# Channel sums of a product and of its square formed beside the product stage; the finishing stage reads its scales from a table

## The chip, the cores and the metric

The kernel runs on one core of a Trainium2 chip. Times are microseconds of device time, a median over executions. The engines are named as in the profile: PE (TensorE matmuls, with PEld for its weight loads), DVE (VectorE), ACT (ScalarE), POOL (GpSimd) and SP (SyncE, which here only starts DMAs). Each runs its own instructions in order, and they meet at semaphores.

## The reference

The input `x` is an image of 384 x 384 positions with 128 channels. One layer is computed, in two halves:

```python
# first half, on x normalised over its channels (twice, the second time with a gain and a shift)
left  = mask * (x @ Wl + bl) * sigmoid(x @ Wgl + bgl)
right = mask * (x @ Wr + br) * sigmoid(x @ Wgr + bgr)
gate  = sigmoid(x @ Wg + bg)
out = einsum('bikc,bjkc->bijc', left, right)      # 128 products of 384 x 384 matrices, one for each channel
out = layernorm(out, cg, cb)                      # over the 128 channels of each position
x = x + (out @ Wo + bo) * gate
# second half: tokens = positions; 64 experts each take their 8 best tokens
logits = layernorm(x) @ gate_w.T + gate_b         # softmax over the tokens, top 8 for each expert
# gather, two expert layers with a gelu between, scatter-add
```

The layer norm over channels of `out` needs, for each of the 147,456 positions, a sum of the 128 channels' products and a sum of their squares.

## The kernel before, in words

Five functions follow each other, and a barrier of all engines stands between them.

`prepare` folds norms and biases into weights. `project` walks over the 384 rows of the image, computes left and right with their gates and writes them to a scratch in HBM, ordered by channel. On the way it keeps a scale and a shift for each position, `x_scale` and `x_shift` (128 x 1152 numbers each), in SBUF until the end.

`multiply` walks over the 128 channels. For a channel it holds a left and a right matrix as 128 x 1152 tiles, which came with SP's loads into `raw`. ACT copies each into `hi` (L582, a rounded form), DVE computes `lo = raw - hi` (L614), and PE forms the product from three terms, hi hi, hi lo and lo hi, in 27 matmuls of 384 columns (L646 to L650), nine for each of three row blocks `r`. The row blocks lie in three PSUM banks; ACT copies block 0 to `prod` (L587), DVE copies blocks 1 and 2 (L623), and ACT starts the store of the 576 KB to HBM (L592). `hi`, `lo`, `prod` and the PSUM banks have two copies each, so that channel `ch` waits for what channel `ch - 2` has used: the copies to `prod` wait for the store of `ch - 2` to land. POOL has nothing to do here.

`finish_rows` walks over 192 pairs of rows. Its engines have their own step functions, written out by hand, in which each stage runs for a pair some steps earlier or later: with `TURN = 2`, `RECORD = 2`, `NORM1 = 4` and so on. In step `pair`, the parts that matter here are:

- PE turns the tokens of `pair + 2` (L806) and the product of `pair + 2` (L814, six transposes, only for the statistics), forms the gate (L821) and multiplies the product by `wo_c` (L828, to `ps_y`), turns the normalised result of `pair - 5` (L836) and forms the logits (L843).
- DVE scales `ps_y` by the product's 1/std and adds the bias (L953, six instructions), applies the gate (L961), records the statistics of `x1` (L936) and of the turned product (L942, six instructions each), divides half of `x1` by its std (L728), and once in four pairs searches the eight largest logits (L970, L979) and copies what it found to `cand_v` and `cand_i` (L974, L981).
- POOL adds the branch to the input (L775, twice), divides the other half of `x1` (L728), and turns the statistics of both kinds into scales in `half_scale` (L294 to L302): five small operations and a power, on 128 x 12 numbers, six for `x1` and six for the product.
- ACT normalises the input (L870, six instructions), copies turned tiles out of PSUM (L878, L888), takes the tanh of the gate (L883) and the exponentials of the logits (L905).

`experts` does the second half for the tokens found.

Of the kernel before, what the change touches and what calls it, by code (L numbers as in the profile page):

```python
# [4 lines left out]
F32 = mybir.dt.float32  # L5
# [70 lines left out]
def steps(eng, step, count, body, lead, first=1):  # L76
# [7 lines left out]
    for n in range((whole - 1) * body, (whole + 1) * body):  # L84
        step(Step(n // body, n % body, body, count))


def mk_metaformer(nc, x, mask, ln_g, ln_b, Wl, bl, Wr, br, Wgl, bgl, Wgr, bgr, cg, cb, Wo, bo, Wg, bg,
# [3 lines left out]
    prod_d = nc.dram_tensor("product_scratch", [C, N, N], F32).ap()  # L92

# [15 lines left out]
    with ExitStack() as keep:  # L109
# [7 lines left out]
        x_scale = sb("x_scale", [P, N, T])  # L117
        x_shift = sb("x_shift", [P, N, T])
        with ExitStack() as early:
            sb, _, _ = tensors(early)  # L120
            w_hi = sb("w_hi", [C, 4 * C], F32R)
# [5 lines left out]
            project(nc, tensors, x_rows, sides_d, ident, w_hi, w_lo, mask_T, x_scale, x_shift)  # L127
        multiply(nc, tensors, sides_d, prod_d)
        sb, _, _ = tensors(keep)
        cand_v = sb("cand_v", [P, NG, K])  # L130
# [4 lines left out]
                    x_scale, x_shift, cand_v, cand_i, exp_sum, w1_a, weight1)  # L135
        experts(nc, tensors, out_tokens, ident, x_scale, x_shift, cand_v, cand_i, exp_sum, w1_a, weight1,
# [169 lines left out]
def project(nc, tensors, x_rows, sides_d, ident, w_hi, w_lo, mask_T, x_scale, x_shift):  # L306
# [4 lines left out]
    with ExitStack() as stack:  # L311
# [24 lines left out]
        stored = [sem(f"p1_stored{n}") for n in range(2)]  # L336
        block = stack.enter_context(nc.Block())

        @block.sync
        def _(sp):  # L340
# [33 lines left out]
            for piece in range(2 * T):  # L374
                store(NB - 1, (NB - 1) % 2, piece)
            for buf in range(2):
                sp.wait_ge(stored[buf], 16 * 2 * T * (NB // 2))

# [50 lines left out]
        def _(pool):  # L429
            pool.wait_ge(half_set, 1)  # L430

            def scales(row):
# [16 lines left out]
                pool.tensor_copy(x_scale[:, bass.ds(row.number(), 2), :], s[:, 3].rearrange("p (r t) -> p r t", t=T))  # L449
                pool.tensor_copy(x_shift[:, bass.ds(row.number(), 2), :], s[:, 5].rearrange("p (r t) -> p r t", t=T))  # L450
# [77 lines left out]
def multiply(nc, tensors, sides_d, prod_d):  # L528

    RT = N // P  # L530
    U = 2
    with ExitStack() as stack:  # L532
# [4 lines left out]
        prod = sb("prod", [P, U, RT, N])  # L537
# [7 lines left out]
        stored = [sem(f"p2_stored{n}") for n in range(U)]  # L545
# [27 lines left out]
        def _(act):  # L573
            def upper(ch):
                if ch.k == 0:
# [5 lines left out]
                for side in range(2):  # L581
                    act.activation(hi[ch.k][:, side].rearrange("p t (i z) -> p (t i) z", z=2), part(ch, side), ACT.Copy).then_inc(hi_done, 1)  # L582

            def copy(ch):
                act.wait_ge(summed, ch.number(1, RT))
                after(act, stored[ch.k], ch.group(U) * 16)
                act.activation(prod[:, ch.k, 0, :], ps[ch.k * RT][:], ACT.Copy).then_inc(copied_a, 1)  # L587

            def store(ch):
                act.wait_ge(copied_a, ch.number(1))  # L590
                act.wait_ge(copied_v, ch.number(1))
                act.dma_start(prod_d[bass.ds(ch.number(), 1)].rearrange("c (r p) j -> p (c r) j", p=P),  # L592
                              prod[:, ch.k]).then_inc(stored[ch.k], 16)
# [9 lines left out]
            steps(act, step, C, U, 1)  # L603
            for k in range(U):
                act.wait_ge(stored[k], 16 * (C // U))

        @block.vector
        def _(dve):
            def lower(ch):
                for side in range(2):  # L610
                    dve.wait_ge(hi_done, ch.number(side + 1, 2))
                    if side == 0:
                        after(dve, summed, ch.number(-RT, RT))
                    dve.tensor_tensor(lo[ch.k][:, side].rearrange("p t (i z) -> p (t i) z", z=2), part(ch, side),  # L614
                                      hi[ch.k][:, side].bitcast(F32).rearrange("p t (i z) -> p (t i) z", z=2),
                                      ALU.subtract).then_inc(lo_done, 1)

            def copy(ch):
                for r in range(1, RT):
                    dve.wait_ge(summed, ch.number(r + 1, RT))  # L620
                    if r == 1:
                        after(dve, stored[ch.k], ch.group(U) * 16)
                    last = dve.tensor_copy(prod[:, ch.k, r, :], ps[ch.k * RT + r][:])  # L623
                last.then_inc(copied_v, 1)
# [7 lines left out]
            steps(dve, step, C, U, 1)  # L632

        @block.tensor
        def _(pe):
            def step(ch):
                if not ch.exists():
                    return
                k = ch.k
                pe.wait_ge(lo_done, ch.number(2, 2))  # L640
                after(pe, copied_a, ch.number(1 - U))
# [12 lines left out]
            steps(pe, step, C, U, 0)  # L654


def finish_rows(nc, tensors, x_rows, out_rows, prod_d, ident, wg_c, wo_c, bo_bc, gate_wT, gate_b2,
                x_scale, x_shift, cand_v, cand_i, exp_sum, w1_a, weight1):
# [6 lines left out]
    ADD, RECORD, NORM1, TURN1, LOGITS, SEARCH, PLACES, EXPS = 1, 2, 4, 5, 6, 7, 8, 8  # L665
# [3 lines left out]
    with ExitStack() as stack:  # L669
# [8 lines left out]
        st = sb("st3", [P, 2, 2, 2, T, 6])  # L678
        small = sb("small3", [P, 4, 5, 4 * T])
        minus_half = sb("minus_half3", [P, 4 * T])  # L680
# [6 lines left out]
        exps = sb("exps", [P, GT])  # L687
        ps_x = pb("ps3_x", [C, N])
        ps_g = pb("ps3_g", [P, N])
        ps_o = [pb(f"ps3_o{n}", [P, N]) for n in range(2)]  # L690
        ps_y = [pb(f"ps3_y{n}", [P, N]) for n in range(2)]
# [5 lines left out]
        st_set = sem("p3_st")  # L697
# [8 lines left out]
        oT_done = sem("p3_oT")  # L706
# [8 lines left out]
        o_stats = sem("p3_ostats")  # L715
# [9 lines left out]
        def over_std(eng, pair, h):  # L725

            s = small[:, (pair.k + RECORD) % 4]
# [609 lines left out]
```

## Time and profile before

| | |
|---|---|
| three executions timed | median 3264.96 us (3261.99 to 3265.61) |
| the profiled execution | 3269.12 us, of which the span from the first to the last instruction is 3267.4 us |
| granted TensorE clock, mean | 0.962 |
| busy in the span | PE 2824.7, DVE 2645.2, ACT 2340.4, POOL 1979.0 us |
| `multiply`, from its first matmul to its last copy | 1072.06 to 1777.40 us |
| `finish_rows`, the stretch looked at (up to its last division on DVE) | 1791.40 to 3143.60 us |

Busy time is a union over an engine's instructions. Matmuls overlap each other, so a busy PE is not a PE at its peak. Idle time is given with what ended it, and "issue" there is time for which no other engine is shown as the cause.

### The profile page before, as it was taken

The page shows a single profiled execution, that of the slowest core. Times are in us where ns is not written, and L with a number is a line of the kernel's source. Part 1 is how long each engine was busy: PE and PEld are TensorE (multiplying, and loading weights), DVE is VectorE, ACT ScalarE, POOL GpSimd, SP SyncE. Part 2 cuts the span into 40 slices and gives each one's busy share as a digit, 9 for nine tenths or more (in the row PEclk, how much of TensorE's full clock was granted, in tenths as well). Part 3 has the DMA queues.
Part 4 walks back from the last instruction along what each step waited for, and adds up shares of the span by engine and source line. Part 5 has one row for each costly group of instructions (what it writes and reads, how often), then busy time and mean ns, then how long its engine had stood idle before and what let it go on. Part 6 is the DMA issues. An engine that isn't in the chain of part 4 may idle for free. (4 is left out here: it accounts for less than half of the span.)

```text
span 3267.4 us, 78518 instructions
## 1 busy us (share of the span) xinstructions
PE 2824.7 (86%) x17591; PEld 2330.5 (71%) x17591; DVE 2645.2 (81%) x7714; ACT 2340.4 (72%) x5479; POOL 1979.0 (61%) x4474
## 2 busy tenths in 40 slices
PE   6999999999994889888988888888888888888835
PEld 4777777777773788888987776667676667666713
DVE  5888888888883566666665899999999999999952
ACT  5899999999993455545555888888888888888820
POOL 4777777777772000000000888888888888888861
PEclk8999999999997899999999999999999999999967
DMA  3877777777777888888985865555555556555536
GB/s 86 232 231 231 231 231 231 231 231 231 231 231 248 302 310 319 328 323 323 328 309 201 283 175 165 169 172 169 166 171 171 167 168 173 167 167 171 145 107 240
DMA packets 861513, 715.93 MB, mean 219 GB/s; under 512 B 19910, under 2 KB 807884, under 8 KB 849164
## 3 DMA queue, kind: packets, MB, share of 16 engines
q1 hardware_dynamic: 809740, 639.20, 63.5%
q10 hardware_dynamic: 51200, 75.51, 6.2%
q0 software_dynamic: 512, 0.53, 0.1%
q8 instruction: 24, 0.39, 0.1%
q14 instruction: 37, 0.30, 0.0%
HBM read 412.49 MB, written 302.25 MB: 219 GB/s over the span
## 5 line engine op out<-in xcount | busy, mean ns | idle before, releaser
L410 DVE SCALAR_TENSOR_TENSOR stage<-ps_w,mask_T,gates 128x256 f32 (+1 forms) x1152 | 489.4, 478 | 107.9 <-ACT gates L514 107.6
L614 DVE TENSOR_TENSOR lo<-raw,hi 128x1152 fp32r<-128x1152 f32 x256 | 336.2, 1355 | 211.9 <-ACT hi L582 138.2
L646 PE MATMUL ps_p<-hi 128*128 128x384 f32 x1152 | 403.6, 350 | 115.5 <-DVE lo L614 113.8
L870 ACT ACTIVATE xn<-x,x_shift,x_scale 128x128 f32<-128x128 f32 x1152 | 482.4, 490 | 16.1 <-DMA x<-in_x_dram 16.1
L478 PE MATMUL ps_w<-w_hi,xT_hi 128*128 128x512 f32 x1152 | 487.3, 423 | 0.0
L302 POOL TENSOR_TENSOR small<-small,minus_half 128x12 f32<-128x12 f32 x196 | 452.3, 2308 | 28.2 <-issue 0.4
L767 POOL MEMSET minus_half<- 128x12 f32 x1 | 0.1, 108 | 773.3 <-POOLq L532 773.3
L582 ACT ACTIVATE hi<-raw 128x1152 fp32r (+1 forms) x256 | 302.1, 1230 | 223.6 <-PE ps_p L650 166.0
L480 PE MATMUL ps_w<-w_hi,xT_lo 128*128 128x512 f32 x1152 | 456.6, 396 | 0.0
L479 PE MATMUL ps_w<-w_lo,xT_hi 128*128 128x512 f32 x1152 | 455.2, 395 | 0.0
L499 ACT ACTIVATE xn<-xin,small 128x128 f32<-128x128 f32 x960 | 411.0, 488 | 45.8 <-POOL small L444 37.8
L514 ACT ACTIVATE gates<-ps_w 128x256 f32<-128x256 f32 x1152 | 384.9, 376 | 58.3 <-PE ps_w L480 56.0
L775 POOL TENSOR_TENSOR x<-branch,x 128x384 f32<-128x384 f32 x384 | 376.6, 1002 | 59.4 <-issue 59.4
L648 PE MATMUL ps_p<-lo,hi 128*128 128x384 f32 x1152 | 395.1, 343 | 0.0
L650 PE MATMUL ps_p<-hi,lo 128*128 128x384 f32 x1152 | 395.0, 343 | 0.0
L953 DVE SCALAR_TENSOR_TENSOR ps_y<-ps_y,small,bo_bc 128x128 f32<-128x128 f32 x1152 | 315.1, 347 | 67.9 <-POOL small L302 66.1
L821 PEld LDWEIGHTS ps_g<-wg_c,xnT 128*128 128x128 f32 x2304 | 287.9, 192 | 113.0 <-issue 113.0
L821 PE MATMUL ps_g<-wg_c,xnT 128*128 128x128 f32 x2304 | 339.9, 284 | 1.1 <-ACT gates L883 1.0
L883 ACT ACTIVATE gates<-ps_g 128x384 f32<-128x384 f32 x384 | 188.5, 491 | 210.7 <-PE ps_g L821 207.5
L836 PE MATMUL ps_t<-ident,x1n 128*128 128x128 f32 x1152 | 201.7, 285 | 155.7 <-POOL x1n L728 149.7
L646 PEld LDWEIGHTS ps_p<-hi 128*128 128x128 f32 x1152 | 223.7, 194 | 140.6 <-DVE lo L614 88.4
L828 PE MATMUL ps_y<-wo_c,prodT 128*128 128x128 f32 x2304 | 294.9, 278 | 33.4 <-DVE branch L961 33.3
(177 smaller groups left out, 6511.6 us busy)
## 6 DMA issues: line engine op xcount, KB each, us to landing
sides_scratch<-stage SPq DMA_DIRECT2D x144, 1024.0 KB, 6.7
raw<-sides_scratch SPq DMA_DIRECT2D x96, 1536.0 KB, 8.2
xin<-in_x_dram SPq DMA_DIRECT2D x192, 384.0 KB, 6.9
product_scratch<-prod ACTq DMA_DIRECT2D x128, 576.0 KB, 7.4
prodT<-product_scratch SPq DMA_DIRECT2D x192, 384.0 KB, 4.1
x<-in_x_dram SPq DMA_DIRECT2D x192, 384.0 KB, 4.7
out_dram<-x SPq DMA_DIRECT2D x192, 384.0 KB, 3.2
w_a<-in_L_ffn_weight_dram SPq DMA_DIRECT2D x8, 2048.0 KB, 13.0
```

Of the source, the lines that this page charges most:

```text
L302: pool.tensor_tensor(s[:, 3], s[:, 1], minus_half[:], ALU.pow).then_inc(done, 1)
L410: dve.scalar_tensor_tensor(stage[:, bass.ds(buf, 1), t, :, :, ii // 2, :, ii % 2].rearrange("p b s g c -> p (b s g) c"), ps_w[tile][:, 0:2 ...
L478: pe.matmul(dst[:], hi[:, at], w_hi[:], start=True, stop=False)
L479: pe.matmul(dst[:], hi[:, at], w_lo[:], start=False, stop=False)
L480: pe.matmul(dst[:], lo[:, at], w_hi[:], start=False, stop=True).then_inc(proj_done, 1)
L499: last = act.activation(xn[:, k % (U // 2), t, :], xin[:, k, t * C:(t + 1) * C], ACT.Identity, bias=s[:, 5, at:at + 1], scale=s[:, 3, at:a ...
L514: act.activation(gates[:, tile, :], ps_w[tile][:, 2 * C:4 * C], ACT.Sigmoid).then_inc(sig_done, 1)
L646: pe.matmul(ps[k * RT + r][:], hi[k][:, 0, t, at], hi[k][:, 1, t, :], start=(t == 0), stop=False)
L648: pe.matmul(ps[k * RT + r][:], hi[k][:, 0, t, at], lo[k][:, 1, t, :], start=False, stop=False)
L650: last = pe.matmul(ps[k * RT + r][:], lo[k][:, 0, t, at], hi[k][:, 1, t, :], start=False, stop=(t == T - 1))
L821: last = pe.matmul(ps_g[:, t * C:(t + 1) * C], xnT[pair.k % 2 * 2 + h][:, t * P:(t + 1) * P], wg_c[:], start=True, stop=True)
L870: last = act.activation(xn[:, pair.k % 2, h, t, :], xin[:, pair.k, h, t * C:(t + 1) * C], ACT.Identity, bias=x_shift[:, bass.ds(row, 1), t ...
```

## The change

- `multiply` forms the channel sums as it goes. `moment1` (in `p_scale`) collects the products: DVE adds each channel's whole `prod` (128 x 1152) to it, in step `ch + 1` after that step's `lo`. `moment2` collects the squares: ACT now copies blocks 0 and 1 and squares both from PSUM into `square`; POOL adds these two (128 x 384 each), squares block 2 itself from `prod`, and adds that, with a drain before and after. `prod` has three copies. After the last channel a chain over DVE, ACT, PE and POOL's sums makes 1/std of every position, turns it with nine transposes and leaves it in `p_scale`.
- `x_scale` and `x_shift` are written to HBM at the end of `project` and read back at the start of `finish_rows`, so that their SBUF is free in between.
- `finish_rows` has no product transposes and no product statistics; the bias step takes its scale from `p_scale`. `half_scale` works on six numbers for each pair of rows in place of twelve. DVE takes over one third of ACT's normalisation (two instructions for each pair). POOL takes over the copies to `cand_v` and `cand_i`. `ps_y` has four copies. The exponentials overwrite the logits, one step later, after the places were found.

```diff
 def multiply
+    DEEP = 3
-        prod = sb("prod", [P, U, RT, N])
+        prod = sb("prod", [P, DEEP, RT, N])
+        moment2 = sb("moment2", [P, RT * N])
+        square = sb("square", [P, 2, N])
+        moment1 = p_scale
...
         @block.scalar
             def copy(ch):
-                act.wait_ge(summed, ch.number(1, RT))
-                after(act, stored[ch.k], ch.group(U) * 16)
-                act.activation(prod[:, ch.k, 0, :], ps[ch.k * RT][:], ACT.Copy).then_inc(copied_a, 1)
+                after(act, stored[ch.k % DEEP], ch.group(DEEP) * 16)
+                after(act, moment1_set, ch.number(2 - DEEP))
+                for r in range(2):
+                    act.wait_ge(summed, ch.number(r + 1, RT))
+                    act.activation(prod[:, ch.k % DEEP, r, :], ps[ch.k % U * RT + r][:], ACT.Copy).then_inc(copied_a, 1)
+                    after(act, (moment2_set, square_read)[r], ch.number())
+                    act.activation(square[:, r, :], ps[ch.k % U * RT + r][:], ACT.Square).then_inc(squared, 1)
...
+            act.activation(root, var, ACT.Sqrt).then_inc(root_set, 1)
+            for t in range(T):
+                act.wait_ge(turned, t + 1)
+                act.activation(p_scale[:].rearrange("p (n t) -> p n t", t=T)[:, :, t], ps[t][:], ACT.Copy,
+                               scale=C / 2.0).then_inc(scale_set, 1)
...
         @block.vector
             def copy(ch):
...
+                dve.tensor_copy(prod[:, ch.k % DEEP, RT - 1, :], ps[ch.k % U * RT + RT - 1][:]).then_inc(copied_v, 1)
+
+            def add(ch):
...
+                dve.tensor_tensor(moment1[:], moment1[:], prod[:, ch.k % DEEP].rearrange("p r j -> p (r j)"),
+                                  ALU.add).then_inc(moment1_set, 1)
             def step(ch):
                 if (ch + 1).exists():
                     lower(ch + 1)
+                if (ch - 1).exists():
+                    add(ch - 1)
                 if ch.exists():
                     copy(ch)
...
+            then(dve.tensor_tensor(mean_sq, moment1[:], moment1[:], ALU.mult))
+            then(dve.scalar_tensor_tensor(var, moment2[:], float(C), mean_sq, ALU.mult, ALU.subtract))
+            dve.tensor_scalar(var, var, 0.0, C * C * CONV_EPS2, ALU.max, ALU.add).then_inc(var_set, 1)
+            dve.wait_ge(root_set, 1)
+            then(dve.reciprocal(inv, root))
+            then(dve.tensor_tensor(half, inv, inv, ALU.mult))
+            then(dve.scalar_tensor_tensor(half, half, -0.5, var, ALU.mult, ALU.mult))
+            dve.scalar_tensor_tensor(rstd, half, 1.5, inv, ALU.add, ALU.mult).then_inc(rstd_set, 1)
+        @block.gpsimd
+        def _(pool):
+            def add(ch):
+                m2 = moment2[:].rearrange("p (r j) -> p r j", r=RT)
+                pool.wait_ge(squared, ch.number(1, 2))
+                pool.tensor_tensor(m2[:, 0], m2[:, 0], square[:, 0, :], ALU.add)
+                pool.wait_ge(squared, ch.number(2, 2))
+                pool.tensor_tensor(m2[:, 1], m2[:, 1], square[:, 1, :], ALU.add).then_inc(square_read, 1)
+                pool.drain()
+                pool.wait_ge(copied_v, ch.number(1))
+                last = prod[:, ch.k % DEEP, RT - 1, :]
+                pool.tensor_tensor(square[:, 0, :], last, last, ALU.mult).then_inc(last_read, 1)
+                pool.drain()
+                pool.tensor_tensor(m2[:, RT - 1], m2[:, RT - 1], square[:, 0, :], ALU.add).then_inc(moment2_set, 1)
...
 def finish_rows
-                if (pair + TURN).exists():
-                    pool.wait_ge(o_stats, pair.number(2 + 2 * TURN, 2))
-                if (pair - RECORD).exists():
-                    pool.wait_ge(x1_stats, pair.number(2 - 2 * RECORD, 2))
-                half_scale(pool, st[:, pair.k % 2].rearrange("p a h t s -> p (a h t) s"), small[:, pair.k % 4],
+                pool.wait_ge(x1_stats, pair.number(2, 2))
+                half_scale(pool, st[:, pair.k % 2].rearrange("p h t s -> p (h t) s"), small[:, pair.k % 4],
...
+            def keep_found(pair):
...
+                pool.wait_ge(top_found, pair.group(GROUP, 1))
+                pool.tensor_copy(cand_v[:, bass.ds(g, 1), :].rearrange("p g k -> p (g k)"),
+                                 top_v[:, slot, :]).then_inc(kept, 1)
+                pool.wait_ge(place_done, pair.group(GROUP, 1))
+                pool.tensor_copy(cand_i[:, bass.ds(g, 1), :].rearrange("p g k -> p (g k)"),
+                                 top_i[:, slot, :]).then_inc(kept, 1)
...
-                    last = pe.transpose(ps_o[h][:, t * C:(t + 1) * C], prodT[pair.k][:, h, t * P:(t + 1) * P], ident[:])
...
-                for t in range(T):
+                for t in range(T - 1):
                     last = act.activation(xn[:, pair.k % 2, h, t, :], xin[:, pair.k, h, t * C:(t + 1) * C],
...
+                    dve.tensor_scalar(xn[:, pair.k % 2, h, T - 1, :], xin[:, pair.k, h, (T - 1) * C:T * C],
+                                      x_scale[:, bass.ds(row, 1), T - 1], x_shift[:, bass.ds(row, 1), T - 1],
+                                      ALU.mult, ALU.add).then_inc(xn_dve, 1)
...
-                    last = dve.bn_stats(st[:, pair.k % 2, 0, h, t, :], ps_o[h][:, t * C:(t + 1) * C])
```

## Rows read from the trace of the kernel before

**Rows 1.** Busy time by stage; columns: us, PE, PEld, DVE, ACT, POOL, PEclk, DMA share, GB/s.
```profile
1072.06:1777.40 705.34, 643.93 (x3456) 618.96 (x3456) 459.13 (x509) 354.87 (x381) 0.00 (x0) 0.96 0.83 305
...
1791.40:3143.60 1352.20, 1148.23 (x8799) 932.66 (x8797) 1254.26 (x4352) 1081.55 (x2573) 1193.48 (x1750) 0.99 0.59 172
```

**Rows 2.** Groups by line, 1072 to 1778 us; busy us, mean ns, idle before, releasers.
```profile
L646 PE MATMUL ps_p<-hi 128*128 128x384 f32 x1152 | 403.6, 350 | 115.5 <-DVE lo L614 113.8 <-ACT prod L587 0.5
...
L614 DVE TENSOR_TENSOR lo<-raw,hi 128x1152 fp32r<-128x1152 f32 x255 | 334.9, 1355 | 161.4 <-ACT hi L582 87.7 <-PE ps_p L650 73.6
L582 ACT ACTIVATE hi<-raw 128x1152 fp32r (+1 forms) x253 | 298.8, 1230 | 173.8 <-PE ps_p L650 166.0 <-issue 6.8 <-DMA raw<-sides_scratch 0.9
...
L623 DVE COPY prod<-ps_p 128x384 f32<-128x384 f32 x256 | 133.7, 552 | 84.8 <-DMA product_scratch<-prod 50.2 <-PE ps_p L650 33.9
L587 ACT ACTIVATE prod<-ps_p 128x384 f32<-128x384 f32 x128 | 62.5, 488 | 174.1 <-DMA product_scratch<-prod 150.8 <-PE ps_p L650 23.2
```

**Rows 3.** View of the tile prod: what its writers waited for (us, times), store times.
```profile
  DMA product_scratch<-prod: 201.0, 86
...
DMA to landing us min/median/max: 3.0/7.4/13.2
```

**Rows 4.** Timeline of PE, two matmuls 27 apart; start us, us.
```profile
1083.06 0.33 PE L650 MATMUL ps_p<-hi,lo 128*128 128x384 f32 x1
...
1087.74 0.33 PE L650 MATMUL ps_p<-hi,lo 128*128 128x384 f32 x1
```

**Rows 5.** Groups by line, 2000 to 3000 us, the finishing stage.
```profile
L302 POOL TENSOR_TENSOR small<-small,minus_half 128x12 f32<-128x12 f32 x144 | 332.3, 2307 | 20.5
L775 POOL TENSOR_TENSOR x<-branch,x 128x384 f32<-128x384 f32 x287 | 281.5, 1002 | 46.9 <-issue 46.9
...
L953 DVE SCALAR_TENSOR_TENSOR ps_y<-ps_y,small,bo_bc 128x128 f32<-128x128 f32 x860 | 235.2, 346 | 47.0 <-POOL small L302 45.5
...
L942 DVE BATCH_NORM_STATS2 st<-ps_o 128x6 f32<-128x128 f32 x861 | 183.0, 278 | 0.0
...
L728 POOL TENSOR_TENSOR x1n<-x,small 128x384 f32<-128x384 f32 x143 | 118.5, 829 | 0.0
...
L300 POOL TENSOR_TENSOR small<-small 128x12 f32<-128x12 f32 x143 | 47.0, 328 | 21.0
...
L974 DVE COPY cand_v<-top_v 128x8 f32 x36 | 27.8, 771 | 0.0
```

**Rows 6.** All of POOL's waits, 2000 to 3000 us: total, times, longest.
```profile
POOL x L775 <- issue: 46.9, 144, 0.6
```

**Rows 7.** View of line 287 in `project`, the same power on 6 columns; ns min/median/max.
```profile
L287 POOL TENSOR_TENSOR small<-small,minus_half x192: 1339/1340/1371, 32.0 to 1005.3; 128x6 f32<-128x6 f32 x192
```

**Rows 8.** Timelines of DVE and POOL, where both read SBUF; start us, us.
```profile
2002.01 1.96 POOL L775 TENSOR_TENSOR x<-branch,x 128x384 f32<-128x384 f32 x2 [0.28 <-issue]
2002.26 0.77 DVE L974 COPY cand_v<-top_v 128x8 f32 x1
...
2410.61 0.61 POOL L300 TENSOR_TENSOR small<-small 128x12 f32<-128x12 f32 x1
2410.61 0.54 DVE L728 TENSOR_TENSOR x1n<-x,small 128x384 f32<-128x384 f32 x1
...
3126.55 0.82 POOL L728 TENSOR_TENSOR x1n<-x,small 128x384 f32<-128x384 f32 x1
3127.22 0.57 DVE L728 TENSOR_TENSOR x1n<-x,small 128x384 f32<-128x384 f32 x1
...
3138.52 0.56 DVE L728 TENSOR_TENSOR x1n<-x,small 128x384 f32<-128x384 f32 x1 [3.70 <-POOL small L302]
3138.64 1.12 POOL L728 TENSOR_TENSOR x1n<-x,small 128x384 f32<-128x384 f32 x1 [0.16 <-issue]
3140.86 0.16 DVE L974 COPY cand_v<-top_v 128x8 f32<-128x8 f32 x1
```

**Rows 9.** Busy time in one stretch between `project` and `multiply`, columns as in the first group.
```profile
1020.00:1030.00 10.00, 0.00 (x0) 0.00 (x0) 0.00 (x0) 0.00 (x0) 0.00 (x0) 0.50 1.04 282
```

More of the change, by code:

```diff
@@ L73, in exists, with steps @@
         return not isinstance(self.q, int) or 0 <= self.number() < self.count
-def steps(eng, step, count, body, lead, first=1):
+def steps(eng, step, count, body, lead, first=1, more=0):
     for n in range(-lead, first * body):
@@ L83, in steps @@
             step(Step(q, k, body, count))
-    for n in range((whole - 1) * body, (whole + 1) * body):
+    for n in range((whole - 1) * body, (whole + 1) * body + more):
         step(Step(n // body, n % body, body, count))
@@ L574, in upper @@
             def upper(ch):
-                if ch.k == 0:
+                if ch.k % 2 == 0:
                     g = ch.number() // CW
@@ L794, in step @@
                     over_std(pool, pair - NORM1, 1).then_inc(x1n_pool, 1)
-                if (pair + TURN).exists() or (pair - RECORD).exists():
-                    scales(pair)
-            steps(pool, step, HALF, U, TURN, first=2)
+                if (pair - RECORD).exists():
+                    scales(pair - RECORD)
+                ended = pair - PLACES
+                if ended.exists() and ended.k % GROUP == GROUP - 1:
+                    keep_found(ended)
+            steps(pool, step, HALF, U, 0, first=2)
         @block.tensor
@@ L849, in step @@
                 for h in range(2):
-                    for stage, at in ((gate, weigh), (tokens, turn), (product, turn), (tokens1, back)):
+                    for stage, at in ((gate, weigh), (tokens, turn), (tokens1, back)):
                         if at.exists():
@@ L909, in step @@
                 turn, weigh, back = pair + TURN, pair + WEIGH, pair - TURN1
+                ended = pair - EXPS
+                if ended.exists() and ended.k % GROUP == GROUP - 1:
+                    exponentials(ended)
                 for h in range(2):
@@ L915, in step, with normalise @@
                     expert_logits(pair - LOGITS)
-                ended = pair - EXPS
-                if ended.exists() and ended.k % GROUP == GROUP - 1:
-                    exponentials(ended)
-            steps(act, step, HALF, U, NORM, first=2)
+            act.wait_ge(tables_in, 32)
+            steps(act, step, HALF, U, NORM, first=2, more=1)
         @block.vector
         def _(dve):
-            dve.memset(st[:], 0.0).then_inc(st_set, 1)
-            dve.wait_ge(st_set, 1)
+            def normalise(pair):
+                dve.wait_ge(loaded[pair.k], pair.group(U, 1) * 32)
+                for h in range(2):
+                    after(dve, xT_done, pair.number(h - 3, 2))
+                    row = pair.number(h, 2)
+                    dve.tensor_scalar(xn[:, pair.k % 2, h, T - 1, :], xin[:, pair.k, h, (T - 1) * C:T * C],
+                                      x_scale[:, bass.ds(row, 1), T - 1], x_shift[:, bass.ds(row, 1), T - 1],
+                                      ALU.mult, ALU.add).then_inc(xn_dve, 1)
             def x1_normalise(pair):
-                dve.wait_ge(scales_done, pair.number(1 + RECORD + TURN))
+                dve.wait_ge(scales_done, pair.number(1))
                 after(dve, x1T_done, pair.number(-3, 2))
```

196 lines of the change are left out of this document (118 added, 78 removed).

## Prediction

> **What bounds the kernel now.** I read the busy time by stage first, then, for the two stages that the change rewrites, the groups by line and the waits, and last the timelines of two engines side by side. No engine is full in the product stage: PE is busy 643.9 of 705.3 us, DVE 459, ACT 355, POOL not at all [rows 1]. A channel takes 705.3 / 128 = 5.51 us. PE alone could do one in 4.68 us: that is the distance of two matmuls 27 apart [rows 4]. The other 0.8 us is a chain: PE waits 113.8 us for `lo` of DVE, DVE for `hi` of ACT, and ACT and DVE, in order, are held by their copies to `prod` [rows 2], which waited 201 us, 86 times, for a store to land; a store takes 7.4 us in the middle case, with two buffers at 5.51 us each [rows 3].
>
> In the finishing stage DVE looks like the bound, busy 1254 of 1352 us [rows 1]. It isn't. All that POOL waits for in 1000 us is 46.9 us of "issue", no other engine at all [rows 6]: it works through its list without a stop, and DVE is what waits, 45.5 us, for POOL's scales [rows 5]. POOL makes 144 powers in those 1000 us, so a pair of rows takes 6.94 us, and that is POOL's own list: two additions of 1.0, a division of 0.83, the power of 2.31, five small operations, and drains between them.
>
> **What the change takes from the finishing stage.** The power shrinks from 12 columns to 6. The same power on 6 columns takes 1.340 us in an earlier stage [rows 7], so each pair is shorter by 2.307 - 1.340 = 0.97 us. The other small operations are nearly all fixed cost; I take 0.07 for the five. POOL gains two copies of 8 columns for each four pairs; the nearest row is the 0.16 us of such a copy on DVE [rows 8], or 0.33 of a small POOL operation [rows 5], so 0.08 to 0.16 for a pair, and I take 0.12. Without collisions that is 6.94 - 0.97 - 0.07 + 0.12 = 6.02 us. With them it is more: DVE's division has two inputs in SBUF, and while it runs POOL stands still. POOL's operation that began together with it took 0.61 us, against a mean of 0.33 [rows 5, 8]. DVE also gets two normalising instructions for each pair, from SBUF to SBUF, and such a thing waits for POOL: a copy of 8 columns took 0.77 us behind POOL's addition and 0.16 without it [rows 8]. Bounds: 0 and 0.4 us for a pair; I take 0.18, so 6.20 us, since DVE meets mostly POOL's small operations at that point of its step. DVE is not the next bound: it loses six records (183.0 us in 143 pairs, 1.28 for a pair) and the copies, and gains two short instructions (0.16 to 0.35 each), so it is at about 5.8. ACT loses two of its six normalisations and PE its product transposes; neither was full [rows 1]. The later exponentials hold ACT until DVE's search is through, once in four pairs; cover is the margin of about 5 us by which DVE may run ahead of POOL, and with that gone it would cost its tail, some 0.4 us for a pair. Sum: 194 steps by 0.74 = 144 us less (from 110 to 180).
>
> **What it adds at the edges.** The tables are 2 x 128 x 1152 x 4 bytes = 1.18 MB, at the 305 GB/s of the product stage 3.9 us; once behind the last stores of the projection, once ahead of the first loads of the finishing, where ACT and DVE wait for both: 8 us (4 if hidden behind stores, 12 if the loads queue). The chain behind the last channel: POOL's last two operations 2.0, seven DVE instructions on 1152 columns at the 1.36 of `lo` 9.5, a square root at the 1.23 of `hi`, nine transposes 1.5, a copy 0.5, some ten handoffs 1.0, together 15.7, less the 3.0 of the fastest store, which the last one needs anyway: 13 us. Neither a reciprocal nor a square root of this width is in the trace; if each takes several times as long it is 25. The Trainium skill (ScalarE: Activation LUTs, What ACT_TABLE_LOAD costs) puts a switch to another function table at about 2.66 us; by it the estimate would be 3 us higher, and no run here shows it.
>
> **What it does to the product stage.** Here the cost decides. For a channel DVE now has three instructions of 1152 columns with both inputs in SBUF (two `lo`, and the sum), 3 x 1.355 [rows 2], and one copy of 0.55 where it had two. That is 4.6 us and would fit into 5.51. ACT has 2 x 1.23 + 4 x 0.49 = 4.4: fits. POOL has four operations of 384 columns, as its addition in the finishing: 4 x 1.0 [rows 5], plus ACT's square of 0.49 in its loop and gaps of about 0.5, so 5.0: fits too. What doesn't fit is the sum of DVE and POOL, because they exclude each other. The last pair of rows in the timeline is the clearest: DVE's division on 384 columns began at 3138.52, POOL's division of the same shape at 3138.64, and POOL's took 1.12 us against a mean of 0.83 [rows 5, 8]. It lost 0.29, from its start to 0.41 us after DVE's: DVE holds it off for its duration less about 0.15. The other way round, DVE's division that began in the last 0.15 us of POOL's took 0.57 and not 0.54 [rows 8]: POOL lets go about 0.1 before its end. And DVE's copy of 8 columns ended when POOL's addition did. So I give each of DVE's three 1.2 us of exclusion and each of POOL's four 0.9: 3.6 + 3.6 = 7.2 us for a channel, if one or the other is always at it. Against it stands the case in which every operation of POOL waits out one of DVE's, 4 x 2.1 = 8.4. I take 7.5, near the lower end, since POOL's gaps (its wait for the square, its drains) lie under DVE's turns. The Trainium skill (SBUF — State Buffer, Who interferes with whom) says that a DVE instruction with two SBUF inputs and a GpSimd instruction that reads SBUF take a shared port in turn, each for the whole instruction. By full durations that is 3 x 1.355 + 4 x 1.0 = 8.07 us, and the whole 3470 us; the trace agrees in kind, with 0.41 of 0.56 us held.
>
> Who waits then: DVE's `lo` is late behind POOL, PE behind `lo`; ACT's square is late behind POOL's last sum (one `square` buffer), and the next `hi` behind it in ACT's order. The third `prod` buffer removes the store waits, but these are no longer what ends last. So 128 x (7.5 - 5.51) = 255 us more (216 at 7.2, 370 at 8.4).
>
> **Sum.** 3269.1 - 144 + 8 + 13 + 255 = 3401 for an execution like the profiled one, which is 4 us above the median of the runs: 3397 us. Everything but the product stage is 3269.1 - 123 - 4 = 3142; a channel at T us gives 3142 + 128 x (T - 5.51).
>
> **The rivals.** *DVE and POOL don't exclude each other in the product stage* (their operations are long there, and the trace shows POOL in front of a two-input DVE instruction only at its very end). Then the third buffer counts: a channel comes between PE's 4.68 and 5.51, held by POOL's loop of 5.0; at 5.2 the time is 3102. For it: each engine by itself fits. Against it: the three collisions above, all one after the other. It ends faster, and so does all that keeps a channel under 6.47 us, where the stage's loss eats the 123 us won. *A partial exclusion*: POOL needs the memory for only part of its 1.0 us, and DVE slips in between. With 0.65 each, 3.6 + 2.6 = 6.2, the time is 3230; over 5.7 to 7.1 us it is 3166 to 3346. Against it: the copy that waited 0.6 us to the end of the addition. *PE's clock falls as well.* With gaps of 2.8 us in each channel, PE may be granted the lower of its two levels more often; after the idle between the stages it was at 0.50, 1.2 GHz [rows 9], while the product stage has 0.96 [rows 1]. At half speed throughout, a channel takes 9.4 us of PE and the time is 3640; at 8.5 us it is 3525. Against it: at half speed PE has no gaps left, so it would be granted the higher level again.
>
> **How the numbers follow.** Exclusion with 7.1 to 8.2 us a channel: 0.60, 3345 to 3486 us, likeliest 3397. No exclusion, 5.0 to 5.6 us: 0.16, 3077 to 3154. Partial: 0.16. Falling clock: 0.08, above 3490. Two executions of this kernel differ by 0.1%, so 0.2% (6.5 us) is about what can be told from no change. Slower: 0.60 + 0.08 + the upper half of the partial case 0.07 = 0.75; same 0.01; faster 0.24. The range 3150 to 3520 holds the first case, the partial one and a bit of the two at the ends, 0.8.
>
> **What would show it.** Right: `lo` and the sum on DVE, and POOL's additions in the product stage, longer than 1.36 and 1.0 us by about what the other takes; the stage some 960 us long, PE's busy share there near 0.65; no wait for stores; POOL's power at 1.34 and about 6.2 us between powers in the finishing, POOL still without waits. Wrong: DVE's and POOL's instructions there at their old durations, or the finishing held by DVE's two new instructions, each behind a POOL addition.

## The result and the profile after

The changed kernel takes 3367.32 us (median of four runs, 3363.62 to 3376.37) against 3263.47 us for the kernel before on the same chip (3255.14 to 3265.61). The ratio is 1.0327, with a 95% interval of 1.0299 to 1.0355: 3.3% slower. The prediction was 3397, slower.

Where the 107.0 us between the two profiled executions (spans 3374.4 and 3267.4) lie is read from the first and last instruction of each stage (the start of each matmul and load, the end of the last search):

| part | before, us | after, us | difference |
|---|---|---|---|
| start to the last matmul of the projection | 1017.6 | 1019.7 | +2.2 |
| from there to the first matmul of the product stage | 54.5 | 57.5 | +3.0 |
| product stage, first to last matmul | 705.0 | 898.5 | +193.6 |
| last matmul to the first load of the finishing | 4.5 | 28.1 | +23.6 |
| finishing, first load to the last search | 1374.6 | 1256.3 | -118.3 |
| the rest | 111.3 | 114.2 | +2.9 |

A channel went from 5.51 to 7.02 us. The busy time by stage of the kernel after, with the columns of [rows 1], has no full engine in the product stage (first row); in the finishing (second row) POOL, at 1051 of 1256 us, is again the one nearly without waits:

```profile
1077.30:1975.80 898.50, 692.00 (x3455) 652.17 (x3456) 751.71 (x508) 495.52 (x762) 769.12 (x506) 0.93 0.71 239
2003.90:3260.00 1256.10, 1049.66 (x7680) 878.60 (x7680) 1156.78 (x3504) 939.06 (x2207) 1051.28 (x1824) 0.93 0.64 188
```

The groups by line from 1300 to 1800 us, the middle of the product stage:

```profile
L655 DVE TENSOR_TENSOR lo<-raw,hi 128x1152 fp32r<-128x1152 f32 x143 | 238.2, 1704 | 84.0 <-ACT hi L612 59.0 <-PE ps_p L743 25.1
L739 PE MATMUL ps_p<-hi 128*128 128x384 f32 x639 | 233.4, 365 | 119.2 <-DVE lo L655 119.2
...
L671 DVE TENSOR_TENSOR p_scale<-p_scale,prod 128x1152 f32<-128x1152 f32 x71 | 153.1, 2156 | 0.0
L717 POOL TENSOR_TENSOR moment<-moment,square 128x384 f32<-128x384 f32 x71 | 136.2, 1918 | 11.3 <-issue 11.3
...
L715 POOL TENSOR_TENSOR square<-prod 128x384 f32<-128x384 f32 x71 | 119.6, 1684 | 16.0 <-issue 16.0
L709 POOL TENSOR_TENSOR moment<-moment,square 128x384 f32<-128x384 f32 x71 | 105.9, 1491 | 42.8 <-ACT square L621 42.8
L711 POOL TENSOR_TENSOR moment<-moment,square 128x384 f32<-128x384 f32 x71 | 72.1, 1016 | 0.0
```

DVE's `lo`, 1355 ns before [rows 2], has a mean of 1704, with not one element more to do. The sum of L671 has the same shape and takes 2156. Of POOL's four operations only L711 has the 1.0 us that POOL's addition has in the finishing [rows 5]. PE waits 119.2 us for `lo` (its longest group of waits here), and behind that stands the wait at the top of the list of waits of the same stretch (us in total, times, longest):

```profile
ACT square L621 <- POOL moment L717: 223.7, 71, 3.2
```

That is 3.15 us in each channel, and ACT's next `hi` comes after it in ACT's order. No wait for a store is in the list. The timelines of POOL and of DVE over one channel (start us, us) show how the loop closes:

```profile
1499.79 1.49 POOL L709 TENSOR_TENSOR moment<-moment,square 128x384 f32<-128x384 f32 x1 [0.60 <-ACT square L621]
1501.24 1.01 POOL L711 TENSOR_TENSOR moment<-moment,square 128x384 f32<-128x384 f32 x1
1502.47 1.71 POOL L715 TENSOR_TENSOR square<-prod 128x384 f32<-128x384 f32 x1 [0.23 <-issue]
1504.35 1.92 POOL L717 TENSOR_TENSOR moment<-moment,square 128x384 f32<-128x384 f32 x1 [0.16 <-issue]
1506.87 1.50 POOL L709 TENSOR_TENSOR moment<-moment,square 128x384 f32<-128x384 f32 x1 [0.61 <-ACT square L621]
```
```profile
1498.25 2.15 DVE L671 TENSOR_TENSOR p_scale<-p_scale,prod 128x1152 f32<-128x1152 f32 x1
1500.33 0.54 DVE L664 COPY prod<-ps_p 128x384 f32<-128x384 f32 x1
1502.14 3.26 DVE L655 TENSOR_TENSOR lo<-raw,hi 128x1152 fp32r<-128x1152 f32 x2 [1.27 <-ACT hi L612]
1505.32 2.16 DVE L671 TENSOR_TENSOR p_scale<-p_scale,prod 128x1152 f32<-128x1152 f32 x1
```

From one L709 to the next are 7.08 us, and POOL never rests for longer than the 0.6 us of ACT's square. L709 begins 0.61 us before DVE's sum ends (1500.40) and takes 1.49 in place of 1.0. L711 falls into the 1.27 us in which DVE has no `hi` to work on, and is not held. L715 waits out the first `lo`, the second `lo` waits out L715, L717 waits out that `lo`, and the next DVE sum waits out L717.

### The profile page after: what moved, and what is told of

Its sections match the earlier page's. It is cut to its first block and busy times, and to the rows that moved or that the text cites. A ratio compares the mean times of both kernels' runs of the same rounds, so it can differ in the third digit from the quotient of the medians.

```text
span 3374.4 us, 77324 instructions
## 1 busy us (share of the span) xinstructions
PE 2768.7 (82%) x16448; PEld 2308.1 (68%) x16448; DVE 2850.9 (84%) x6857; ACT 2335.8 (69%) x5484; POOL 2612.1 (77%) x5059
## 5 line engine op out<-in xcount | busy, mean ns | idle before, releaser
L739 PE MATMUL ps_p<-hi 128*128 128x384 f32 x1152 | 423.7, 368 | 263.6 <-DVE lo L655 263.6
L655 DVE TENSOR_TENSOR lo<-raw,hi 128x1152 fp32r<-128x1152 f32 x256 | 431.4, 1724 | 165.8 <-ACT hi L612 129.3
L923 PEld LDWEIGHTS ps_g<-wg_c,xnT 128*128 128x128 f32 x2304 | 303.4, 201 | 231.3 <-issue 148.2
L874 POOL TENSOR_TENSOR x<-branch,x 128x384 f32<-128x384 f32 x384 | 382.0, 1016 | 68.3 <-issue 36.0
L743 PE MATMUL ps_p<-hi,lo 128*128 128x384 f32 x1152 | 410.6, 356 | 0.0
L621 ACT ACTIVATE square<-ps_p 128x384 f32<-128x384 f32 x256 | 126.8, 495 | 398.4 <-POOL moment L717 398.4
L1059 DVE SCALAR_TENSOR_TENSOR ps_y<-ps_y,p_scale,bo_bc 128x128 f32<-128x128 f32 x1152 | 318.0, 349 | 74.1 <-PE ps_y L932 73.5
L974 ACT ACTIVATE xn<-x,x_shift_f,x_scale_f 128x128 f32<-128x128 f32 x768 | 335.2, 490 | 11.0 <-DMA x<-in_x_dram 11.0
L932 PE MATMUL ps_y<-wo_c,prodT 128*128 128x128 f32 x2304 | 321.5, 295 | 0.0
L932 PEld LDWEIGHTS ps_y<-wo_c,prodT 128*128 128x128 f32 x2304 | 307.6, 212 | 0.0
L291 POOL TENSOR_TENSOR small<-small,minus_half 128x6 f32<-128x6 f32 x192 | 257.4, 1340 | 27.2
L306 POOL TENSOR_TENSOR small<-small,minus_half 128x6 f32<-128x6 f32 x192 | 256.4, 1336 | 27.2
```

Source lines behind the costliest of these rows:

```text
L655: dve.tensor_tensor(lo[ch.k % U][:, side].rearrange("p t (i z) -> p (t i) z", z=2), part(ch, side), hi[ch.k % U][:, side].bitcast(F32).rea ...
L739: pe.matmul(ps[k * RT + r][:], hi[k][:, 0, t, at], hi[k][:, 1, t, :], start=(t == 0), stop=False)
L743: last = pe.matmul(ps[k * RT + r][:], lo[k][:, 0, t, at], hi[k][:, 1, t, :], start=False, stop=(t == T - 1))
L923: last = pe.matmul(ps_g[:, t * C:(t + 1) * C], xnT[pair.k % 2 * 2 + h][:, t * P:(t + 1) * P], wg_c[:], start=True, stop=True)
L932: last = pe.matmul(ps_y[pair.k % 2 * 2 + h][:, t * C:(t + 1) * C], prodT[pair.k][:, h, t * P:(t + 1) * P], wo_c[:], start=True, stop=True)
```

## The experiments

**Is it that both engines read SBUF, or that POOL is in the loop at all?** Four POOL writes of a constant, 1.07 us each, take the place of its four operations (three sums and a squaring); the channel sums of the square are then not formed.

```diff
-                pool.tensor_tensor(m2[:, 0], m2[:, 0], square[:, 0, :], ALU.add)
+                pool.memset(moment2[:], 200.0)
...
-                pool.tensor_tensor(square[:, 0, :], last, last, ALU.mult).then_inc(last_read, 1)
+                pool.memset(moment2[:], 200.0).then_inc(last_read, 1)
```

> The changed kernel with POOL's four operations of a channel in the product stage replaced by memsets of 1152 columns (about 1.0 us each by the 0.83 us per 1000 columns of an earlier memset): same places, same waits, one drain more, but they only write SBUF and read nothing; the sum of squares is a constant, so the output is not the reference's. POOL's steps are written out instead of looped. Theory (DVE's two-input instructions and POOL's reads exclude each other): DVE's lo goes back from 1.70 to 1.36 us and its sum from 2.16 to 1.36, and a channel goes from 7.02 us to POOL's own loop, 4 x 1.05 + 0.6 + gaps = 5.3 to 5.6, so about 3170 us. Rival (the loop of waits around the one square buffer is long by itself, and the port matters little): a channel stays near 7 us, about 3365 us.

It took 3134.26 us (one run; before on that chip 3269.89), 5.22 us a channel. Every engine has the same waits and the same order as in the kernel after, save for one drain more on POOL, whose steps are written out. The groups by line of DVE and POOL from 1300 to 1700 us:

```profile
L655 DVE TENSOR_TENSOR lo<-raw,hi 128x1152 fp32r<-128x1152 f32 x154 | 202.4, 1355 | 66.4 <-ACT hi L612 66.4
...
L671 DVE TENSOR_TENSOR p_scale<-p_scale,prod 128x1152 f32<-128x1152 f32 x77 | 104.1, 1352 | 0.0
...
L709 POOL MEMSET moment<- 128x1152 f32 x77 | 82.0, 1065 | 44.6 <-ACT square L621 44.6
```

With POOL busy for as long but without a read, `lo` is back at 1355 ns to the nanosecond, and the sum is at 1352. So POOL's reads stretch DVE's two-input instructions, not POOL's presence. The loop through POOL remains the bound here (ACT's square waits 98.5 us, 77 times, for the last write), at the length that the prediction gave it without collisions: four operations, a square and gaps, 5.0 predicted and 5.2 measured, which is a little less than the 5.3 to 5.6 expected of this run.

**Take away one of DVE's three reads from SBUF.** The sum takes the product from PSUM instead of from `prod`: three instructions of 384 columns, each with one input in SBUF, and they come right behind DVE's copy of the same channel.

```diff
-                dve.tensor_tensor(moment1[:], moment1[:], prod[:, ch.k % DEEP].rearrange("p r j -> p (r j)"),
-                                  ALU.add).then_inc(moment1_set, 1)
+                for r in range(RT):
+                    if r < 2:
+                        dve.wait_ge(squared, ch.number(r + 1, 2))
+                    at = moment1[:, r * N:(r + 1) * N]
+                    last = dve.tensor_tensor(at, at, ps[ch.k % U * RT + r][:], ALU.add)
+                last.then_inc(moment1_set, 1)
```

> The changed kernel with DVE's sum of products taken from PSUM, three instructions of 384 columns in place of one of 1152 from SBUF, right after DVE's copy of the same channel; the rest as it was. The sum now has one SBUF input. Theory: the first of POOL's four operations goes from 1.49 to about 1.0 us, a channel from 7.02 to 6.5 us (the two lo still exclude POOL), about 3300 us. Rival (POOL's operations are slow for another reason, or DVE's order is what counts): 7.0 us or more, 3365 us or more.

It took 3317.75 us (one run), 6.59 us a channel. The groups by line of DVE and POOL from 1300 to 1700 us:

```profile
L655 DVE TENSOR_TENSOR lo<-raw,hi 128x1152 fp32r<-128x1152 f32 x121 | 210.3, 1777 | 17.7 <-ACT hi L612 11.9 <-PE ps_p L745 5.2 <-issue 0.5
...
L673 DVE TENSOR_TENSOR p_scale<-p_scale,ps_p 128x384 f32<-128x384 f32 x180 | 91.7, 548 | 35.1 <-ACT square L621 31.1
```
```profile
L718 POOL TENSOR_TENSOR moment<-moment,square 128x384 f32<-128x384 f32 x61 | 115.2, 1888 | 9.7 <-issue 9.7
L716 POOL TENSOR_TENSOR square<-prod 128x384 f32<-128x384 f32 x61 | 96.2, 1577 | 14.1 <-issue 13.3 <-DVE prod L664 0.8
L710 POOL TENSOR_TENSOR moment<-moment,square 128x384 f32<-128x384 f32 x60 | 69.9, 1165 | 36.1 <-ACT square L621 36.1
```

The first POOL sum (L710), which had run beside DVE's sum, is down from 1491 to 1165 ns, and that mean mixes two cases: 1017 ns in the 34 of 60 channels in which only the new sums run beside it, 1.48 us in the 19 in which `lo` does. `lo` is still at 1777 ns, against the POOL operations that meet it. The collision goes away where one side stops reading SBUF through a second input, and only there.

**The third product buffer alone**, on the kernel before: neither sums nor tables.

```diff
+    DEEP = 3
+    BODY = U * DEEP
...
-        prod = sb("prod", [P, U, RT, N])
+        prod = sb("prod", [P, DEEP, RT, N])
...
-                after(act, stored[ch.k], ch.group(U) * 16)
+                after(act, stored[ch.k % DEEP], ch.group(DEEP) * 16)
```

> The kernel before with one part of the change alone: three product buffers in place of two. Output is the reference's. Theory (the copies wait for stores 201 us in 705, and PE alone needs 4.68 us): a channel goes from 5.51 to about 5.0 us, about 3200 us. Rival (the DMA engines are at a share of 0.83 there and the wait only moves to another place): within 0.5 per cent of the kernel before.

3196.30 us, ratio 0.9768 (0.9741 to 0.9795): 4.905 us a channel, near the 4.68 of PE alone [rows 4]. The waits from 1300 to 1600 us:

```profile
ACT hi L584 <- PE ps_p L652: 112.5, 61, 2.5
...
ACT prod L589 <- DMA product_scratch<-prod: 17.1, 19, 1.4
```

What waited 201.0 us for stores in the whole stage before [rows 3] waits some 17 us in 300 here, and ACT now mostly waits for PE. So one part of the change, by itself, was a gain of 2.3%, and the sums covered it.

**And in the changed kernel?** The same buffer taken out again.

```diff
-    DEEP = 3
+    DEEP = 2
```

> The changed kernel with two product buffers in place of three. Output is the reference's. Theory: at 7.0 us a channel the stores, 6.1 us to land, are no longer what ends last, so the third buffer is worth little there: a channel within 0.2 us of 7.0, about 3365 to 3390 us. Rival (the third buffer is what the product stage gains by, under any load): 0.6 us a channel slower as in the kernel before, 3440 us.

3364.62 us (one run), 7.014 us a channel against 7.020. At 7 us a channel a store has landed before its buffer is wanted (the middle store takes 6.1 us now), with two buffers as with three.

**All sums on DVE, none on POOL.** ACT copies and squares all three row tiles, DVE adds the squares, two of the three sums of squares stand in PSUM, and POOL is idle in this stage. (With all three in SBUF there is no room for the larger `square` buffer: it needs 4608 bytes of a partition where 3136 are left, so that form has no time.)

```diff
+            def add_squares(ch):
+                dve.wait_ge(squared, ch.number(RT, RT))
+                dve.wait_ge(moment2_set, ch.number(1))
+                for r in range(RT):
+                    last = dve.tensor_tensor(moment2[r], moment2[r], square[:, r, :], ALU.add)
+                last.then_inc(moment2_set, 1)
...
-        @block.gpsimd
-        def _(pool):
-            def add(ch):
...
```

> The changed kernel with nothing on POOL in the product stage: ACT copies and squares all three blocks, DVE adds both sums; two thirds of the sum of squares lie in the two free PSUM banks, so that the larger square buffer fits, and DVE adds them in three instructions of 384 columns ahead of lo. Output is the reference's. Theory: nothing excludes anything; DVE has 2.63 + 1.33 + 1.5 = 5.5 us of work a channel, ACT 2.3 + 6 x 0.39 + 0.4 = 5.0, PE 4.9 as with the third buffer alone, so 5.4 to 5.6 us a channel, about 3160 to 3190 us, faster than both kernels. Rival (the sums are too much work beside the product, whoever does them): 6 us a channel or more, 3240 us or more.

3130.99 us, ratio 0.9576 (0.9545 to 0.9607), with 5.218 us a channel: faster than both kernels, and faster than was expected. Next to it, **two of POOL's sums left on POOL** (squares of the first two row tiles, the third sum on DVE):

```diff
+                for r in range(2):
+                    pool.wait_ge(squared, ch.number(r + 1, RT))
+                    pool.tensor_tensor(moment2[r], moment2[r], square[:, r, :], ALU.add).then_inc(square_read, 1)
```

> As the kernel without POOL's part, but POOL adds the squares of blocks 0 and 1 (two operations of 384 columns a channel in place of four), and DVE only block 2's, into PSUM. Output is the reference's. Theory: the exclusion counts by the sum of the turns, now 3 x 1.2 + 2 x 0.9 = 5.4 us if neither ever rests, and POOL's own loop is short (0.6 + 2 x 1.0 and two turns of DVE, 5 us), so 5.3 to 5.6 us a channel: no better than without POOL, 3150 to 3190 us. Rival (any operation of POOL beside DVE's two-input instructions costs the stage its full length): 1.8 us a channel above the kernel without POOL, 3390 us.

3222.23 us, ratio 0.9854 (0.9822 to 0.9886), 5.904 us a channel: longer than was expected. DVE doesn't idle in either kernel, so the difference is a price. DVE's timeline over one channel, first without POOL, then with its two sums:

```profile
1500.41 2.67 DVE L655 TENSOR_TENSOR lo<-raw,hi 128x1152 fp32r<-128x1152 f32 x2
1502.95 1.40 DVE L663 TENSOR_TENSOR p_scale<-p_scale,prod 128x1152 f32<-128x1152 f32 x1
1504.22 1.53 DVE L670 TENSOR_TENSOR moment<-moment,square 128x384 f32<-128x384 f32 x3
1505.62 2.67 DVE L655 TENSOR_TENSOR lo<-raw,hi 128x1152 fp32r<-128x1152 f32 x2
```
```profile
1502.26 3.44 DVE L657 TENSOR_TENSOR lo<-raw,hi 128x1152 fp32r<-128x1152 f32 x2
1505.62 2.17 DVE L665 TENSOR_TENSOR p_scale<-p_scale,prod 128x1152 f32<-128x1152 f32 x1
1507.71 0.55 DVE L671 TENSOR_TENSOR moment<-moment,square 128x384 f32<-128x384 f32 x1
1508.17 3.43 DVE L657 TENSOR_TENSOR lo<-raw,hi 128x1152 fp32r<-128x1152 f32 x2
```

Read from start to start. Alone, a 1152-column instruction occupies DVE for 1.27 us (2.54 for the two `lo`) and an addition of 384 columns for 0.47 (1.40 for three). With two POOL sums the two `lo` take 3.36 and the sum 2.09, so 0.82 more each time: every POOL sum costs DVE 0.82 us. To form the same sum itself costs DVE 0.47. Two sums handed to POOL therefore lengthen the channel by 2 x (0.82 - 0.47) = 0.70 us, and 5.904 - 5.218 is 0.69. The 5.4 us in what was expected of this kernel left out the 0.47 of DVE's own sum.

**The finishing: what do DVE's two normalisations cost POOL?** ACT does all six, as before the change.

```diff
-                for t in range(T - 1):
+                for t in range(T):
...
-            def normalise(pair):
...
-                    dve.tensor_scalar(xn[:, pair.k % 2, h, T - 1, :], xin[:, pair.k, h, (T - 1) * C:T * C],
...
```

> The changed kernel with ACT normalising all three parts in the finishing stage, as before the change, and DVE none. Output is the reference's. Theory (the finishing gained 0.60 us a pair and not 0.74 because DVE's two normalising instructions and POOL exclude each other): POOL's short operations go back from 0.40 and 0.29 to 0.2 us, a pair goes from 6.34 to 6.1 us, about 3320 us. Rival (ACT, which waits for the places before its exponentials, becomes the bound with two instructions more): 6.4 us a pair or more, 3375 us or more.

3342.85 us (one run, some 24 us less), the finishing 1227.5 us instead of 1256.3. POOL's groups by line in it, first after (2300 to 3200 us), then this kernel (2300 to 3000 us):

```profile
L825 POOL TENSOR_TENSOR x1n<-x,small 128x384 f32<-128x384 f32 x141 | 128.2, 909 | 0.0
...
L298 POOL TENSOR_TENSOR small<-st 128x6 f32<-128x6 f32 x141 | 56.5, 401 | 8.9 <-DVE st L1050 5.4
L299 POOL TENSOR_TENSOR small<-st 128x6 f32<-128x6 f32 x141 | 40.6, 288 | 0.0
...
L304 POOL TENSOR_TENSOR small<-small 128x6 f32<-128x6 f32 x141 | 28.3, 201 | 20.7
```
```profile
L825 POOL TENSOR_TENSOR x1n<-x,small 128x384 f32<-128x384 f32 x112 | 92.6, 827 | 0.0
L304 POOL TENSOR_TENSOR small<-small 128x6 f32<-128x6 f32 x113 | 56.3, 498 | 16.6
L299 POOL TENSOR_TENSOR small<-st 128x6 f32<-128x6 f32 x112 | 23.2, 207 | 0.0
L298 POOL TENSOR_TENSOR small<-st 128x6 f32<-128x6 f32 x112 | 22.8, 203 | 0.0
```

With the normalisations gone, L298, L299 and L825 are 0.20, 0.08 and 0.08 us shorter. But DVE's part of L825 (two inputs in SBUF; the prediction calls it a division, it is a multiplication by the finished scales) now falls beside L304 and holds that one: 0.30 lost. In the kernel after, the same multiplication lay beside L298. The two instructions in one pair, after first:

```profile
2501.05 0.72 DVE L825 TENSOR_TENSOR x1n<-x,small 128x384 f32<-128x384 f32 x1
2501.32 0.51 POOL L298 TENSOR_TENSOR small<-st 128x6 f32<-128x6 f32 x1
```
```profile
2505.21 0.55 DVE L825 TENSOR_TENSOR x1n<-x,small 128x384 f32<-128x384 f32 x1
2505.40 0.41 POOL L304 TENSOR_TENSOR small<-small 128x6 f32<-128x6 f32 x1
```

Counted over the 141 pairs of the kernel after, L298 takes 0.49 us in the 98 in which that multiplication runs beside it, and 0.20 in the 43 in which only normalisations do. By themselves the normalisations stretch L299 alone, to 0.28 to 0.30. So most of what POOL loses here it loses to the multiplication, and taking the normalisations out has moved it more than removed it. A pair went from 6.34 to 6.19 us (113 in 700 us), where 6.1 was expected: 0.36 - 0.30 = 0.06 comes from these four lines, 0.06 from the idle time ahead of L298 (8.9 us in 141 pairs, none here), and 0.02 from the two L874 of a pair (1012 and 1001 ns).

**The two together**: all sums on DVE, all normalisations on ACT.

> The sums on VectorE alone (one core of work for all of them, none on GpSimd) together with all six normalisations of a pair on ScalarE. Theory, in which GpSimd's list sets the finishing and is lengthened by VectorE's instructions with two SBUF ports, and in which VectorE, without GpSimd beside it, sets 5.2 us a channel: the two savings add, since they lie in different stages. 3131 - (1256.3 - 1227.5) = 3102 us, with 5.2 us a channel and a finishing of 1225 us. Rival: without GpSimd's part the finishing stage is left with something else as its bound (ScalarE, which then has six normalisations, three powers' exponentials and the logs), so the saving was an accident of the other run: about 3130 us.

3104.71 us, ratio 0.9506 (0.9490 to 0.9522), with 5.216 us a channel and a finishing of 1228.2 us. The savings add to within 3 us, and this is the fastest version that was run, 4.9% under the kernel before. What POOL's addition in the finishing waits for is still "issue" alone, 32.5 us in 800 (the group's row; times us, mean ns, idle before):

```profile
L854 POOL TENSOR_TENSOR x<-branch,x 128x384 f32<-128x384 f32 x258 | 252.6, 1000 | 32.5 <-issue 32.5
```

## Why the prediction was right, step by step

| term of the sum | predicted, us | measured, us |
|---|---|---|
| product stage | +255 | +193.6 |
| steps of the finishing | -144 | -122.2 |
| tables at the two edges | +8 | +6.9 |
| chain behind the last channel | +13 | +23.6 |
| not in the sum (projection, the rest) | 0 | +5.1 |
| together | +132 | +107.0 |

That the two sums lie only 25 us apart is in part luck: 61 us too much in the product stage stand against 22 that the finishing gained less, 11 that the chain took more, and 5 that were left out.

**The deciding step held.** DVE and POOL each fit into a channel, their sum doesn't, because DVE's two-input instructions and POOL's reads exclude each other. The run with writes in place of reads shows the kind of it and the two with two sums and with none its price. The mechanism was right and its size was off: 7.5 us a channel predicted, 7.02 measured, 61 us of the 255, and 7.02 lies just under the 7.1 to 8.2 that the prediction gave to this case. The prediction had a lower end of 7.2 from 3 x 1.2 + 4 x 0.9 and chose 7.5, for operations that find the other engine at work. By the measured prices the lower end is 3 x 1.27 + 4 x 0.82 = 7.09, with POOL's shorter L715 counted like an addition. The channel sits on it: read from the timelines above, the pauses of the one (DVE's 1.27 us without `hi`, POOL's 0.6 for the square) are filled by the other's turns. Here the bound itself would have been the right choice. The Trainium skill (SBUF — State Buffer, Who interferes with whom) has the exclusion, also that a GpSimd instruction that only writes does not take part; the runs agree on both. Its "for the whole instruction" (the same page, SBUF: two separate sides) gave 8.07 us. The runs show less than that, 0.82 of 1.0 us for a POOL sum, and the sum that went by the collisions in the trace was nearer.

**Who waits then** came out as told: `lo` late behind POOL, PE behind `lo` (119.2 us in 500), ACT's square behind POOL's last sum, no wait for stores. The run with two buffers shows that the third gives nothing there, the run with the third buffer alone that it had 74 us to give. PE's busy share was 0.77 and not 0.65: matmuls took somewhat longer (365 ns for the first group, 350 before) at a granted clock of 0.93 against 0.96, and the channel was shorter than predicted.

**The finishing.** The power went to 1.336 us a pair, 1.34 predicted; POOL again has hardly a wait for another engine (13.5 us in 900). The pair takes 6.34 us (142 powers in 900 us), 0.14 over the forecast, and the term of the collisions is what was too small: 0.18 taken, inside bounds of 0 and 0.4, while the three lines above lose 0.36. "DVE meets mostly POOL's small operations" was right and is no comfort: a small operation that waits out a DVE instruction loses as much as a long one. The DVE instruction that costs most is its multiplication, not the two new ones. Without collisions the pair would be at 5.98, and 6.02 was predicted.

**The edges.** There are 3.0 us more ahead of the product stage and 3.9 ahead of the finishing, where ACT's first normalisation comes 8.3 us behind the first load and not 4.4. Both are put down to the tables, for which 8 were predicted: the first of the two gaps is 57.4 to 58.0 us in all eight kernels with tables that have a time, and 54.5 and 55.0 in the two without (the kernel before and the third buffer alone). The chain behind the last channel was put at 15.7 us and took 28.1. Two of its terms were wrong, as its timeline shows (POOL's and DVE's rows, the last POOL sums to the end):

```profile
1978.91 0.99 POOL L709 TENSOR_TENSOR moment<-moment,square 128x384 f32<-128x384 f32 x1 [0.60 <-ACT square L621]
1979.86 2.11 POOL L711 TENSOR_TENSOR moment<-moment,square 128x384 f32<-128x384 f32 x1
1982.12 0.83 POOL L715 TENSOR_TENSOR square<-prod 128x384 f32<-128x384 f32 x1 [0.16 <-issue]
1983.11 0.99 POOL L717 TENSOR_TENSOR moment<-moment,square 128x384 f32<-128x384 f32 x1 [0.16 <-issue]
```
```profile
1984.19 1.36 DVE L694 TENSOR_TENSOR raw<-p_scale 128x1152 f32<-128x1152 f32 x1 [3.08 <-POOL moment L717]
...
1986.97 0.76 DVE L696 TENSOR_SCALAR raw<-raw 128x1152 f32<-128x1152 f32 x1
1988.96 7.35 DVE L698 RECIPROCAL raw<-raw 128x1152 f32<-128x1152 f32 x1 [1.23 <-ACT raw L639]
1996.35 1.36 DVE L699 TENSOR_TENSOR raw<-raw 128x1152 f32<-128x1152 f32 x1
```

The reciprocal takes 7.35 us where 1.36 was taken from `lo`, and POOL, a good channel behind PE, needs 8 us after the last matmul (1976.1 to 1984.1) and not the 2.0 of "its last two operations": 6.0 + 6.0 = 12 of the 12.4 us. The bound of 25 that the prediction gave for a slow reciprocal or square root covers the 23.6. The load of the function table for the square root cost nothing on the path (ACT's timeline):

```profile
1979.65 1.28 ACT L639 ACT_TABLE_LOAD   x1
```

It took 1.28 us while ACT had nothing to do until DVE's L696 at 1987.7. The Trainium skill (ScalarE: Activation LUTs, What ACT_TABLE_LOAD costs) puts the load at about 1283 ns and the drain with it at some 1380 more; the load agrees, as do those in the trace of the kernel before (1283 ns), a drain is not in the trace, and the 2.66 us that the prediction named beside its sum didn't lie on the path.

**The rivals.** No exclusion (5.2 us a channel, 3102 us) is refuted by `lo` at 1704 ns; its time is about what the kernels without POOL's reads do reach, 5.22 us and 3131 to 3134. Partial exclusion (5.7 to 7.1 us) holds the measured 7.02 at its upper end by number. Its reason, that POOL takes the memory for 0.65 of its 1.0 us, does not hold: the price was 0.82. A falling clock would have made 8.5 us or more. The granted clock was 0.93 in place of 0.96. It did fall inside channels, to 0.50 (1.2 GHz) from 1499.6 to 1503.0 us for one, and `lo` waited for PE 20 times in 71 channels (25.1 us). But of 115 channels in the middle of the stage there are 32 in which PE took 6.2 us from its first matmul to its last and not 4.62, and POOL's mean period is 7.06 us in these as in the other 83. So PE was not on the path.

## What to carry to other kernels

Before work is moved from DVE to POOL because POOL is idle, add up the two engines' SBUF turns as if they were one engine: here a 384-column sum on POOL took 0.82 us from a DVE that could have made it in 0.47. Where such a sum fills the period, as it did here, the sum is the forecast: the pauses of each engine were filled by the other. Cost a change's parts apart: the third buffer alone was worth 2.3%, and a product stage that became slower hid it entirely.

## What the hardware did that was not expected

A reciprocal of 128x1152 f32 on DVE took 7.35 us, 6.4 ns a column, 5.4 times the 1.36 us of a two-input operation of the same shape; a square root of that shape on ACT took 1.16 us. GpSimd writing 128x1152 f32 for 1.07 us at a time left DVE's two-input instructions at 1355 ns. DVE's additions of 384 columns with one input in PSUM took 548 ns beside POOL's reads, no more than a copy's 552 without any [rows 2], and a POOL sum beside them alone took 1017 ns. And a small POOL operation of 128x6, 0.20 us by itself, has a mean of 0.50 when a DVE multiplication of 128x384 with two SBUF inputs falls beside it.
